# Dense products of a transformer block cut into four 32-column weight blocks, beside a recurrence

**Profile.** How to read it: one execution, slowest core, us unless ns; L and a number is a source line. 1 busy time by engine, 2 the same in 40 slices (tenths; PEclk the granted TensorE clock), 3 DMA queues, 4 the chain that set the end, 5 groups by cost and what they waited for, 6 DMA issues and landing times.

```text
span 1381.7 us, 73700 instructions
## 1 busy us (share of the span) xinstructions
PE 1225.7 (89%) x33491; PEld 830.0 (60%) x33491; DVE 636.8 (46%) x2405; ACT 657.2 (48%) x2178; POOL 392.4 (28%) x1345
## 2 busy tenths in 40 slices
PE   2788598899999999999999999999999999988887
PEld 0444366666666666666666666666666666654533
DVE  3599802244444444444444444444444444444332
ACT  0355466455555454545454545454545454522211
POOL 2645302332323232323232323231323232323200
PEclk9899889799999999999999999999999999999999
DMA  9000000000000000000000000000000000000000
GB/s 248 1 1 0 1 7 3 2 11 6 14 6 14 6 13 8 12 9 11 9 10 9 11 9 10 9 10 10 10 10 10 10 10 9 9 9 9 5 8 6
DMA packets 15883, 19.57 MB, mean 14 GB/s; under 512 B 3537, under 2 KB 14929, under 8 KB 15570
## 3 DMA queue, kind: packets, MB, share of 16 engines
q1 hardware_dynamic: 13680, 12.07, 3.1%
q10 hardware_dynamic: 1890, 2.79, 0.8%
HBM read 10.66 MB, written 2.10 MB: 9 GB/s over the span
## 4 chain that ended last, share of the span: by engine, by line
PE 56%; DVE 22%; ACT 11%; issue 6%; POOL 4%; DMA 1%; SPq 0%; DVEq 0%; ACTq 0%
PE bank L1214 22%; DVE bank L1006 6%; PE bank L1175 6%; PE bank L1142 6%; PE bank L1129 5%; PE bank L1191 5%; PE bank L1075 4%; ACT hist L713 4%; ACT xp_buf L632 4%; PE bank L1063 3%; POOL scal L377 2%; PE bank L1163 1%; DMA xp_buf<-in_x_dram 1%; DVE work L1015 1%; DVE nw L822 1%
## 5 line engine op out<-in xcount | busy, mean ns | idle before, releaser
L1006 DVE STREAM_TRANSPOSE bank<-bank 128x64 f32<-128x64 f32 x1024 | 271.3, 265 | 588.2 <-PE bank L1214 583.7
L1214 PE MATMUL bank<-wh,hist 128*16 128x64 f32 x16384 | 428.8, 222 | 66.5 <-ACT hist L713 46.1
L713 ACT ACTIVATE hist<-bank 128x4 f32<-128x4 f32 x1024 | 178.3, 174 | 562.1 <-DVE bank L1006 553.6
L1214 PEld LDWEIGHTS bank<-wh,hist 128*16 128x16 f32 x16384 | 249.3, 96 | 250.5 <-ACT hist L713 209.1
L632 ACT ACTIVATE xp_buf<-bank 128x512 f32<-128x512 f32 x512 | 302.2, 594 | 15.5 <-PE bank L1129 13.7
L1142 PE MATMUL bank<-xp_buf,vals 128*17 128x64 f32 x8192 | 232.9, 223 | 0.4 <-ACT xp_buf L632 0.4
L1129 PE MATMUL bank<-qT,kT 96*128 96x64 bf16 x4096 | 210.1, 195 | 16.3 <-ACT xp_buf L632 7.8
L1129 PEld LDWEIGHTS bank<-qT,kT 96*128 96x128 bf16 x4096 | 157.1, 99 | 61.2 <-ACT xp_buf L632 33.9
L1075 PE MATMUL bank<-ident_bf 128*128 128x128 bf16 (+3 forms) x705 | 177.7, 306 | 2.5 <-DVE mod L785 2.5
L1142 PEld LDWEIGHTS bank<-xp_buf,vals 128*17 128x17 f32 x8192 | 138.2, 98 | 27.0 <-issue 3.5
L377 POOL TENSOR_TENSOR scal<-scal,halves 128x1 f32<-128x1 f32 (+1 forms) x210 | 122.1, 582 | 51.4 <-ACT work L696 18.6
(11 more groups left out here) (195 smaller groups left out, 1193.8 us busy)
## 6 DMA issues: line engine op xcount, KB each, us to landing
xp_buf<-in_x_dram SPq DMA_DIRECT2D x4, 512.0 KB, 14.0
wf<-in_L_cond_w_f_dram SPq DMA_DIRECT2D x2, 1024.0 KB, 12.9
work<-in_x_dram SPq DMA_DIRECT2D x32, 64.0 KB, 2.2
work<-work SPq DMA_DIRECT2D x16, 128.0 KB, 2.0
out_dram<-work SPq DMA_DIRECT2D x64, 32.0 KB, 2.1
qf<-in_L_cond_w_ada_dram ACTq DMA_DIRECT2D x2, 768.0 KB
bf<-in_L_cond_b_f_dram ACTq DMA_DIRECT2D x1, 512.0 KB, 12.7
work<-in_L_cond_w_q_dram SPq DMA_DIRECT2D x1, 256.0 KB, 16.4
```

Source lines behind the costliest of these rows:

```text
L713: a.activation(hist[:, :, ROWS * (t + 1):ROWS * (t + 1) + B], z[:, 64:128].rearrange("p (c r) -> p c r", c=2)[:, :, B * m:B * m + B], ACT. ...
L1006: v.transpose(z[:, 64:128], z[:, 0:64]).then_inc(s["tr_v"], 1)
L1214: mm = t_.matmul(z[32 * j:32 * j + ROWS, 0:64], hist[:, c, base:base + ROWS], wh[:, c, 64 * j:64 * j + 64], start=False, stop=(c == 1 and ...
```

**Old kernel.**

- median of 3 runs: 1380.99 us (1378.32 to 1384.71)
- profiled execution, its own time: 1383.51 us
- its span: 1381.7 us
- PE (TensorE matmul) busy: 1225.7 us, 89%
- PEld (TensorE weight load) busy: 830.0 us, 60%
- DVE (VectorE) busy: 636.8 us, 46%
- ACT (ScalarE) busy: 657.2 us, 48%
- POOL (GpSimd) busy: 392.4 us, 28%
- granted TensorE clock, mean: 0.977
- share of PE in the chain that ended last: 56%
- PE busy on L1175 (first feed-forward matrix), 512 records: 92.4 us
- PE busy on L1191 (second feed-forward matrix), 256 records: 85.3 us

**Task.**

```python
def plin(x, w, b):
    return expmap0(logmap0(x) @ w + b)
...
attn_out = plin(_from_heads(out_h), w_o, b_o)
...
ff = plin(plin(xm, w_f1, b_f1), w_f2, b_f2)
...
def step(prev_h, xw_t):
    next_h = jnp.tanh(xw_t + prev_h @ Wh)
    return (next_h, next_h)
```

**Modification.** Each product of the attention-output matrix and of the two feed-forward matrices is issued as four matmuls. Each takes 32 of the 128 stationary columns (rows of the product), writes 32 partitions of the same bank, and streams the same 256 columns of the weight matrix. The first feed-forward matrix had eight slots of 128 columns with both halves of the contraction in each; it now has eight slots of 256 columns and one half each. Semaphores, slots and banks stay.

```diff
+            def product(dst, src, cols, start, stop):
+
+                for j in range(QUAD):
+                    r = slice(32 * j, 32 * j + 32)
+                    mm = t_.matmul(dst[r, :], src[:, r], cols, start=start, stop=stop, skip_group_check=True)
+                return mm
+
...
-                    mm = t_.matmul(b_bank[:, 0:D], aT[:, c, :], wo[:, c, :], start=(c == 0), stop=(c == DC - 1))
+                    mm = product(b_bank[:, 0:D], aT[:, c, :], wo[:, c, :], c == 0, c == DC - 1)
...
-                    bk, o = (a_bank, b_bank)[n // 4], P * (n % 4)
-                    for c in range(DC):
-                        mm = t_.matmul(bk[:, o:o + P], aT[:, c, :], wf1[:, c, n * P:(n + 1) * P],
-                                       start=(c == 0), stop=(c == DC - 1))
+                    quarter, c = n // DC, n % DC
+                    bk, o = (a_bank, b_bank)[quarter // 2], D * (quarter % 2)
+                    mm = product(bk[:, o:o + D], aT[:, c, :], wf1[:, c, quarter * D:(quarter + 1) * D],
+                                 c == 0, c == DC - 1)
...
-                    mm = t_.matmul(m_bank[:, 256:512], y1T[:, c, :], wf2[:, c, :], start=(c == 0), stop=(c == FC - 1))
+                    mm = product(m_bank[:, 256:512], y1T[:, c, :], wf2[:, c, :], c == 0, c == FC - 1)
```

**Predicted.** A recurrence of 1024 steps, sharing TensorE with the products, was taken to set the pace, with its own cycle of about 1.00 us the next limit. Saving 15 x 18 x 0.085 = 23 us gave 1358 us, range 1340 to 1378 us.

**After the run.** Change in run time: -1.6%.

| | before | after |
|---|---|---|
| median, runs side by side | 1379.83 us (1378.32 to 1384.71, 4 runs) | 1359.88 us (1356.61 to 1363.38, 4 runs) |
| ratio after to before | | 0.9842, 95% interval 0.9819 to 0.9865 |
| profiled execution, its own time; its span | 1383.51; 1381.7 us | 1361.28; 1359.5 us |
| share of PE in the chain that ended last | 56% | 49% |
| step, first feed-forward matrix, plain | 1.100 us | 1.010 us |

A step is the time from one recurrent transpose on VectorE (L1006) to the next. Step lengths in this text are means of one slot over tiles 1 to 13 of the trace. "Plain" is a slot with a product and no transposes; the very first slot of the first matrix waits for its input and stands apart.

The account below looks back on a forecast made before the run.

Parts of the forecast that it names:

- The rate of a block product: Product slots on TensorE: four 32-column blocks streaming 256 columns cost 0.43 us, against 0.63 to 0.64 us before.
- blocks stream side by side and their loads hide: Narrow blocks on TensorE: sixteen of 64 streamed columns take 0.64 us in all, though one record alone lasts about 0.22 us.
- 0.2 us less TensorE time in each of the 18 product slots: Every product slot of a tile: blocks save 0.2 us of TensorE time, of which not all comes out.
- The count of fifteen tiles: Fifteen of the sixteen tiles run their products beside the recurrence and so gain.
- The limit: Recurrence step: the matmul, transpose and tanh cycle then sets the end at about 1.00 us, giving back up to 0.10 us.
- 15 x 18 x 0.085 = 23 us: Whole gain: fifteen tiles, 18 product slots each, 0.085 us taken per step.
- The way to a slower kernel: Block products: second records hold up next blocks, 1.07 us a product, kernel near 1495 us; chance of slower 0.12.

**Why the prediction was right in time and partly wrong in cause.**

The kernel went from 1379.83 to 1359.88 us; 1358 us was predicted. **The main cause of the gain is that TensorE no longer changes between narrow column blocks and wider weight loads in 14 of the 18 product slots of a tile, in fourteen tiles.** The recurrence got 17.6 us shorter by it. In such a slot a full-width product cost 0.63 us behind 16- or 17-column matmuls for 0.43 us of streaming, and the recurrent burst behind it 0.35 us. After a block product in a row of narrow matmuls the same burst cost 0.22 us. That is 0.20 us on the way in and 0.13 us on the way back. Cut into two blocks of 64 columns in place of four of 32, with the same streams side by side, the products cost 0.58 us and the kernel took 1379.78 us, against 1383.41 us for the kernel before beside it.

- **The rate of a block product (0.43 us against 0.63 to 0.64 us) was right**, read off sixteen narrow blocks that took 0.64 us together. (The prediction calls them attention-output products; they are the probability-value products.) Three block products in a row took 1.29 us.
- **The reason given for it was wrong: "blocks stream side by side and their loads hide", as though the loads of a wide product did not.** They did already: at the same granted clock of 1.00 three wide products in a row took 1.49 us before, one wide slot of the first matrix behind a transpose 0.45 us. With the first matrix regrouped to half as many wide loads and nothing else changed the kernel took 1381.83 us against 1382.92 us, and its slots 1.09 us against 1.10 us. With blocks and twice as many loads it took 1360.76 us. With one full-width matmul of 0.05 us put among the blocks of five steps a tile, these went from 1.01 to 1.06 us.
- **The failed step is "0.2 us less TensorE time in each of the 18 product slots".** The prediction had read that a wide product costs only 0.43 us behind a transpose, and did not follow it up. In the four slots that share a step with transposes there is still a change of width. The first matrix's two saved 0.06 us each. The second matrix's two got longer, from 1.150 us each to 1.224 and 1.160 us: the product went from 0.43 to 0.57 us there and the burst behind it from 0.35 to 0.22 us, which is 0.01 us more in all. With the wide matmul put back in these two slots the steps took 1.213 and 1.150 us. The other 0.06 us of the first one is a wait of its transposes for VectorE, whose 0.71 us instruction now ends too late for them.
- **The count of fifteen tiles was one too high.** In the last one full-width bf16 matmuls stand ahead of most products. A wide product cost 0.44 us behind them and a burst 0.35 us; in blocks it is 0.57 and 0.22 us, and the 18 slots together took 0.27 us more than before.
- **The limit was right.** The cycle of matmul, transpose and tanh was put at about 1.00 us; plain steps went from 1.100 and 1.088 us to 1.010 and 1.011 us. With every second product left out, the plain steps stayed at 1.011 us. So of 0.33 us taken off TensorE in a plain step only 0.08 to 0.09 us came out.
- **The size, 15 x 18 x 0.085 = 23 us, was near in part by luck, as errors of both signs cancel.** The slots gave 1.25 us a tile where 18 x 0.085 = 1.53 us had been taken: the four with transposes gave 0.035 us together instead of 0.34 us, and the first slot of the first matrix, which waits for its input and then has the whole product ahead of the next burst, gave 0.196 us instead of 0.085 us. Fourteen tiles of 1.25 us make the recurrence 17.6 us shorter. The medians differ by 2.3 us more than that. The feed-forward products ahead of the recurrence, left out of the sum, took 2.5 us less, but part of it goes with a higher granted clock (0.87 against 0.78 on the mean), and no run tells how much.
- **The way to a slower kernel did not come.** It had the two records of one block follow each other and hold up the next block, 1.07 us for a product. The eight records did not queue: a product took 0.43 us, and all eight loads were out within 0.18 us.

The Trainium skill's page "TensorEngine Tiling (Array Packing)", in its section "Tiling Modes", says that "Changing tiling mode (not just tile) drains the TensorE". The traces agree that such a change costs time, and put a price on it here: 0.20 us into full width for f32, 0.15 us into two blocks of 64, 0.11 us into full width for bf16, 0.13 to 0.14 us back. The page "TensorE: Matmul & The Clock Gate", in the section "Part 3: Packing small matmuls — row/col tiling", has weight loads overlap running matmuls only where their row groups differ, or into the background weight buffer. The four blocks here have all 128 rows in common, and three products with 24 records took 1.29 us, just their streaming, so their loads did overlap; whether through that buffer no run here shows.

What stays open: how the price splits into emptying the array and a first load that nothing covers. It differs with the width and type of the load (0.20, 0.15 and 0.11 us), which looks like the load's share, but no run took the two apart. The 0.13 us back are paid by a burst with the same 16-column loads that costs 0.22 us without a change, so there the width of its loads alone is not the reason.

**What to carry to other kernels.**

Look at what stands before and after a matmul on TensorE, not only at its own size. Where short narrow-block matmuls surround a wide one, cutting the wide one into blocks of their width took 0.33 us of TensorE time off each such place here. Where the matmul ahead is full width and the one behind narrow, the same cut gained nothing: 0.14 us more in the product, 0.13 us less behind it. Then ask what limit comes next: here a cycle of 1.01 us left 0.09 us of that 0.33 us.

**What the runs showed of the hardware.**

All figures are at a granted clock of 1.00 (2.4 GHz).

- A product of 128x128 by 256 columns in f32 takes 0.43 us of TensorE time in all three forms (one wide matmul, two blocks of 64, four blocks of 32) once the array is in that form (three in a row: 1.49, 1.45 and 1.29 us, the first two with one entry in them). Blocks on different output partitions stream fully side by side.
- Going from 16 or 17 columns a block to 32 costs nothing (product 0.43 us right behind them); going to 64 costs 0.15 us and to 128 costs 0.20 us in f32.
- A transpose as a full-width f32 matmul pays the same way: the two of a step add 0.37 us to the chain behind narrow blocks, and 0.22 us behind a full-width product in the chain before (at 662.86 us).
